# Eight graphs through two mixtures and two graph layers: the order of steps in the four full passes, computed or written out

**Trace summary.** One profiled execution on the slowest core, in us unless ns is written; L12 is line 12 of the kernel. 1 busy time (PEld: TensorE's weight loads), 2 busy tenths in 40 slices (PEclk: granted clock), 3 DMA queues, 4 the chain that ended last, 5 costly groups with the idle time before them and its releaser, 6 DMA issues.

```text
span 2943.4 us, 44320 instructions
## 1 busy us (share of the span) xinstructions
PE 2104.0 (71%) x13857; PEld 1211.6 (41%) x13857; DVE 1789.5 (61%) x5240; ACT 1348.5 (46%) x2490; POOL 1123.5 (38%) x1207
## 2 busy tenths in 40 slices
PE   0012713757879886988698877978699879987796
PEld 0011511524446543654355434544465446434243
DVE  5236146676668756885588666966687356337503
ACT  1002512425555664555455545556456445633263
POOL 2747646663760377026712673237501100100000
PEclk9985855878899988999899988999899889988798
DMA  6645946753661366226732575246611221121000
GB/s 186 64 69 94 84 75 139 105 87 85 104 112 51 89 105 126 50 66 107 131 56 80 87 136 60 65 95 117 94 46 57 57 58 41 48 51 29 23 1 8
DMA packets 177888, 230.86 MB, mean 78 GB/s; under 512 B 27327, under 2 KB 123996, under 8 KB 177628
## 3 DMA queue, kind: packets, MB, share of 16 engines
q0 software_dynamic: 33536, 68.75, 23.4%
q1 hardware_dynamic: 144092, 159.02, 19.1%
HBM read 183.76 MB, written 43.52 MB: 77 GB/s over the span
## 4 chain that ended last, share of the span: by engine, by line
PE 32%; DVE 31%; issue 17%; DVEq 5%; ACT 4%; DMA 4%; POOL 4%; SPq 2%; POOLq 0%; ACTq 0%
DVE tmp L1339 10%; PE PA L1695 5%; PE PY L1709 5%; PE PA L1698 5%; PE PH L1646 3%; PE PA L1674 3%; POOL G L905 3%; PE PY L1663 2%; DVEq L973 2%; DVE score L1023 2%; DVE top L1027 2%; DMA HB<-xs_dram 2%; DVE G L1055 2%; DVE res_f L1240 2%; SPq L857 2%
## 5 line engine op out<-in xcount | busy, mean ns | idle before, releaser
L905 POOL DMA_INDIRECT G<-table,slot_idx x792 | 831.8, 1050 | 260.0 <-issue 256.9
L1339 DVE CUSTOM_DVE_ANT_0 tmp<-PA,mask 128x1024 bf16<-128x1024 f32 x512 | 626.6, 1224 | 121.7 <-issue 121.6
L1493 ACT ACTIVATE HB<-PA 128x1024 f32<-128x1024 f32 x512 | 499.5, 1021 | 374.9 <-PE PA L1698 373.8
L1695 PE MATMUL PA<-QS,KS 99*128 99x512 bf16 x1024 | 414.9, 405 | 97.9 <-DVE tmp L1157 38.7
L745 POOL TENSOR_TENSOR pool_pad<-pool_pad 1x1 f32<-1x1 f32 x143 | 27.3, 202 | 1045.6 <-DMA ys_dram<-HB 583.5
L1698 PE MATMUL PA<-identb,mask 128*128 128x128 bf16 x4096 | 418.4, 227 | 0.0
L1674 PE MATMUL PA<-KS,QS 96*128 96x512 bf16 x1024 | 334.7, 416 | 102.5 <-DVE MX L1339 79.7
L1698 PEld LDWEIGHTS PA<-identb,mask 128*128 128x128 bf16 x4096 | 334.3, 102 | 139.0 <-issue 26.7
L1709 PE MATMUL PY<-HB,VS 128*32 128x512 f32 x2048 | 288.3, 637 | 0.2 <-ACT HB L1493 0.2
L741 DVE MEMSET dve_pad<- 1x1 f32 x668 | 39.2, 59 | 367.5 <-DMA G<-table,slot_idx 227.3
L1646 PE MATMUL PH<-W_sb,XT 128*128 x368 | 215.5, 673 | 33.9 <-ACT HB L1475 18.2
(11 more groups left out here) (200 smaller groups left out, 3072.4 us busy)
## 6 DMA issues: line engine op xcount, KB each, us to landing
adjm<-in_adj SPq DMA_DIRECT2D x64, 512.0 KB
adj_sb<-in_adj SPq DMA_DIRECT2D x40, 512.0 KB
G<-table,slot_idx POOLq DMA_INDIRECT x792
parts<-in_adj SPq DMA_DIRECT2D x24, 512.0 KB, 6.5
HB<-xs_dram SPq DMA_DIRECT2D x48, 256.0 KB, 6.3
ys_dram<-HB SPq DMA_DIRECT2D x48, 256.0 KB, 2.3
parts_dram<-parts SPq DMA_DIRECT2D x16, 768.0 KB, 4.0
QS<-parts_dram SPq DMA_DIRECT2D x96, 128.0 KB, 5.7
```

Source lines behind the costliest of these rows:

```text
L905: pool.indirect_dma_start(G[:, t % 2, s, :], None, table, bass.IndirectOffsetOnAxis(slot_idx[:, t, s:s + 1], axis=0), bounds_check=ROWS - ...
L1339: ins = dve.tensor_tensor_reduce(out=junk, in0=psum(ps, step)[:, :], in1=mask[:, t, :], scale=1.0, scalar=LOWEST, op0=ALU.add, op1=ALU.max ...
L1493: act.activation(HB[:, kc % 2, 2 * pr:2 * pr + 2, :], psum(ps, key)[:, :].rearrange("p (h q) -> p h q", h=2), ACT.Exp, scale=float(D) ** - ...
L1695: pe.matmul(o, KS[0:SROWS + PARTS, h, kc * P:(kc + 1) * P], QS[0:SROWS + PARTS, h, half[qh]], start=True, stop=False)
```

**Old kernel.**

| | before |
|---|---|
| median of 3 runs | 2926.72 us (2921.91 to 2933.09) |
| profiled execution: time, span | 2945.09 us, 2943.4 us |
| PE busy | 2104.0 us (71%) |
| DVE busy | 1789.5 us (61%) |
| ACT busy | 1348.5 us (46%) |
| POOL busy | 1123.5 us (38%) |
| chain that ended last | PE 32%, DVE 31%, issue 17%, DVEq 5%, ACT 4%, DMA 4%, POOL 4% |

**Reference program.**

```python
x = x + gnn(adj, layernorm(x))              # max over the first 25 neighbours, then a 256x128 product, relu
x = x + mixture0(layernorm(x))              # 8 experts 128 -> 512 -> 128, gelu, the best 2 of 8 per node
x = x + attention(layernorm(x), adj)        # 8 heads of 16, masked by adj, softmax over 1024 nodes
x = x + mixture1(layernorm(x))              # 6 experts 128 -> 128 -> 128 -> 128, relu, the best 2 of 6 per node
```

**Patch.**

`COURSE`, `Plan`, `planned` and `schedule` go. In their place stands `ORDERS`, a text for each kind of pass, and `written`, which splits it into steps. The texts of the first four and last four passes hold the order that the placement gave; the text "whole", used by the four full passes, is another order of the same steps. The instructions of a step and the waits between steps are as they were.

```diff
-COURSE = { ... }
...
-def schedule(att, unit, near, load, ahead):
...
+ORDERS = {
...
+    "whole": """
+        load_adj.0 load_mask.0 shift take gT gnn lnv.2 sq.2 ln.2 st.0.0.0 deg.0 class.0 load_res st.0.0.1 gnn_add
+        av.0.0.0 st.0.0.2 av.0.0.1 find.0 qT qk.0 sp.0 st.0.0.3 av.0.0.2 st.0.0.4 av.0.0.3 lnv.1 st.0.0.5 av.0.0.4
+        st.0.0.6 qk.1 sp.1 sq.1 av.0.0.5 load_adj.1 st.0.0.7 av.0.0.6 load_adj.2 st.0.1.0 av.0.0.7 st.0.1.1 ln.1 t0
+        deg.1 av.0.1.0 st.0.1.2 lg0 cha.0 ex.0 av.0.1.1 fina.0.0 class.1 find.1 load_adj.3 st.0.1.3 av.0.1.2 st.0.1.4
+        deg.2 av.0.1.3 st.0.1.5 av.0.1.4 finb.0.0 finc.0.0 class.2 rank dest st.0.1.6 find.2 deg.3 gather.0 pmax.0
+        av.0.1.5 st.0.1.7 class.3 av.0.1.6 st.1.0.0 av.0.1.7 st.1.0.1 av.1.0.0 st.1.0.2 fina.0.1 gather.1 av.1.0.1
+        st.1.0.3 find.3 load_adj.4 deg.4 load_adj.5 av.1.0.2 st.1.0.4 class.4 av.1.0.3 st.1.0.5 av.1.0.4 finb.0.1
+        find.4 finc.0.1 st.1.0.6 av.1.0.5 st.1.0.7 av.1.0.6 deg.5 chb.0 st.1.1.0 pmax.1 class.5 av.1.0.7 projt.0
+        mask.0 st.1.1.1 find.5 load_adj.6 deg.6 wt.0 wc.0 av.1.1.0 st.1.1.2 stack.0 class.6 load_mask.1 av.1.1.1
+        st.1.1.3 av.1.1.2 st.1.1.4 projm.0 av.1.1.3 find.6 st.1.1.5 av.1.1.4 st.1.1.6 fina.1.0 load_adj.7 gather.2
+        proja.0 pmax.2 finb.1.0 s.0.0 s.0.1 s.0.2 s.0.3 mask.1 load_mask.2 av.1.1.5 st.1.1.7 finc.1.0 s.1.0 s.1.1
+        deg.7 s.1.2 av.1.1.6 scatter class.7 s.1.3 mask.2 av.1.1.7 v fina.1.1 b.0 ba.0 finb.1.1 gather.3 finc.1.1
+        load_mask.3 s.2.0 s.2.1 projt.1 projm.1 proja.1 xs.0 lnv.3 s.2.2 xs.1 xT.0 up.0 up.1 ut.0 stack.1 xT.1 s.2.3
+        mask.3 load_mask.4 s.3.0 s.3.1 sq.3 up.2 ut.1 s.3.2 s.3.3 dn.0 up.3 gather.4 ut.2 dn.1 up.4 ln.3 s.0.4 s.0.5
+        t1 xs.2 pmax.3 pmax.4 ut.3 dn.2 r1 up.5 ut.4 s.0.6 s.0.7 dn.3 xT.2 up.6 lg1 sm s.1.4 s.1.5 ut.5 dn.4 up.7 ut.6
+        dn.5 find.7 smx u1.0 ye.0 s.1.6 up.8 ys.0 s.1.7 xs.3 u1.1 u2.0 ut.7 s.2.4 s.2.5 dn.6 up.9 ut.8 cha.1 dn.7 xs.4
+        s.2.6 s.2.7 xT.3 up.10 ut.9 dn.8 s.3.4 ex.1 up.11 ut.10 s.3.5 s.3.6 s.3.7 ye.1 dn.9 up.12 gather.5 mask.4
+        load_mask.5 s.4.0 ut.11 dn.10 up.13 ut.12 pmax.5 dn.11 xT.4 up.14 chb.1 s.4.1 s.4.2 u1.2 gather.6 ut.13 dn.12
+        s.4.3 up.15 wt.1 wc.1 s.4.4 s.4.5 b.1 ba.1 y1.0 s.4.6 s.4.7 mask.5 again ye.2 ys.1 ys.2 ut.14 load_mask.6
+        dn.13 up.16 ut.15 dn.14 up.17 ut.16 dn.15 pmax.6 ye.3 s.5.0 s.5.1 acc1.0 u2.1 u1.3 y1.1 acc1.1 u2.2 gather.7
+        pmax.7 xs.5 xT.5 up.18 ut.17 dn.16 s.5.2 s.5.3 up.19 ut.18 dn.17 s.5.4 s.5.5 up.20 ut.19 s.5.6 s.5.7 dn.18
+        up.21 mask.6 load_mask.7 s.6.0 s.6.1 ys.3 u1.4 y1.2 acc1.2 ut.20 dn.19 ye.4 ys.4 s.6.2 s.6.3 u2.3 up.22 s.6.4
+        ut.21 s.6.5 dn.20 u1.5 s.6.6 s.6.7 y1.3 acc1.3 u2.4 load_x mask.7 s.7.0 u1.6 s.7.1 ut.22 dn.21 dn.22 ye.5
+        s.7.2 y1.4 acc1.4 ys.5 s.7.3 lnv.0 u2.5 s.7.4 collect.0 u1.7 y1.5 u2.6 acc1.5 sq.0 u1.8 y1.6 u2.7 acc1.6 s.7.5
+        u1.9 ln.0 store_x collect.1 y1.7 u2.8 u1.10 y1.8 acc1.7 s.7.6 s.7.7 acc1.8 u2.9 u1.11 y1.9 mparts u2.10 acc1.9
+        y1.10 u2.11 y1.11 acc1.10 acc1.11 store mT mc mix.0 mix.1
+    """,
...
+def written(order):
+
+    return [tuple(int(w) if w.isdigit() else w for w in name.split(".")) for name in ORDERS[order].split()]
...
-        self.steps = schedule(att, unit, near, load, ahead)
+        self.steps = written(order)
...
-            passes.append((g, Pass(state, *parts_of)))
+            order = {-4: "first rows", -3: "first search", -2: "first mixture", -1: "first scores", GRAPHS - 4: "no rows left",
+                     GRAPHS - 3: "no search left", GRAPHS - 2: "no mixture left", GRAPHS - 1: "last"}.get(g, "whole")
+            passes.append((g, Pass(state, order, *parts_of)))
```

More of the change, by code:

```diff
@@ L59 @@
 BANKS = {"A": 2, "H": 2, "Y": 2}
[L61 to L70, removed]
[4 rows of a table removed]
[L75 to L78, removed]
-}
@@ L81 @@
[L81 to L100, removed]
@@ L103 @@
[L103 to L207, removed]
-        p.gate(("v",), last_av, ("qT",))
-        p.chain([("stack", 0), ("stack", 1)])
-        p.gate(("stack", 0), ("sp", 1), ("st", 1, 0, TILES - 1) if att else None)
-        p.gate(("stack", 1), ("st", 1, 1, TILES - 1) if att else None)
-        line = [("load_mask", 0)]
[L213 to L218, removed]
-            line += [("s", t, h) for h in range(GH if t < HTILES else HEADS)]
-            if t == HTILES - 1:
-                line += [("s", early, h) for early in range(HTILES) for h in range(GH, HEADS)]
-        if att:
-            p.gate(("mask", 0), ("fina", 0, 1))
-            p.gate(("mask", HTILES), ("finc", 1, 1))
-        p.gate(("s", 0, 0), ("stack", 0), ("gnn_add",) if near else None)
-        p.gate(("s", 0, GH), ("stack", 1))
-        p.threads.append(line)
-        p.chain([("s", TILES - 1, HEADS - 1), ("mparts",), ("mT",), ("mc",)])
-        p.threads[-1].pop(0)
-    if att:
-        line = []
-        for k in range(N1 + 2):
-            if k < N1:
-                line.append(("u1", k))
-            if 2 <= k <= N1 + 1:
-                line.append(("y1", k - 2))
-                p.gate(line[-1], ("u2", k - 2))
-            if 1 <= k <= N1:
-                line.append(("u2", k - 1))
-                p.gate(line[-1], ("u1", k - 1))
-        p.threads.append(line)
-        line = [("acc1", k) for k in range(N1)]
-        for k in range(N1):
-            p.gate(("acc1", k), ("y1", k))
-        p.gate(("u1", 0), ("t1",), ("sp", 1) if unit else None)
-        p.gate(("y1", 0), ("ba", 1))
-        line.append(("store",))
-        p.gate(("store",), ("acc1", N1 - 1))
-        p.threads.append(line)
-    if load:
-        p.threads.append([("gather", t) for t in range(TILES)])
-    if near:
-        p.threads.append([("scatter",), ("collect", 0), ("collect", 1)])
-        p.gate(("scatter",), ("dest",), ("gather", 1) if att and load else None)
-        p.gate(("collect", 0), ("pmax", TILES - 2) if load else None)
-        for q in range(QUADS):
-            p.gate(("xs", q), ("scatter",), ("xT", q - 2) if q >= 2 else last_av)
-            p.gate(("xT", q), ("xs", q), ("lg0",), ("up", HTILES * (q - 1) - 1) if q >= 2 else None)
-            p.gate(("ye", q), ("dn", min(HTILES * (q + 1), BLOCKS) - 1), ("ys", q - 2) if q >= 2 else None)
-            p.gate(("ys", q), ("ye", q))
-            p.gate(("collect", 0), ("ys", q))
-        p.threads.append([("xs", q) for q in range(QUADS)])
-        p.threads.append([("ye", q) for q in range(QUADS)])
-        p.threads.append([("ys", q) for q in range(QUADS)])
-        blocks = [("xT", 0)]
-        for j in range(BLOCKS + 2):
-            if j < BLOCKS:
-                if j % HTILES == HTILES - 2 and j // HTILES + 1 < QUADS:
-                    blocks.append(("xT", j // HTILES + 1))
-                blocks.append(("up", j))
-                p.gate(("up", j), ("xT", j // HTILES))
-            if 1 <= j <= BLOCKS:
-                blocks.append(("ut", j - 1))
-                p.gate(("ut", j - 1), ("up", j - 1))
-            if j >= 2:
-                blocks.append(("dn", j - 2))
-                p.gate(("dn", j - 2), ("ut", j - 2))
-        p.threads.append(blocks)
-        p.threads.append([("mix", 0), ("mix", 1)])
-        for h in range(2):
-            p.gate(("mix", h), ("collect", h), ("ba", 0))
-        if att:
-            p.gate(("ln", 3), ("scatter",))
-        if unit:
-            p.gate(("mparts",), ("dn", BLOCKS - 1))
-    return p
@@ L291 @@
-EMPTIES = {"ye": lambda step: ("yb", step[1]), "acc1": lambda step: ("y1", step[1]),
-           "fina": lambda step: ("av", step[1], step[2]), "finc": lambda step: ("ctx", step[1], step[2]),
-           "proja": lambda step: ("proj", step[1]), "cha": lambda step: ("lg0",) if step[1] == 0 else None,
-           "sm": lambda step: ("lg1",), "wc": lambda step: ("wT", step[1]), "gnn_add": lambda step: ("gnn",),
-           "ba": lambda step: ("b", step[1]), "sp": lambda step: ("qk", step[1]), "mc": lambda step: ("mT",)}
@@ L296 @@
-LATER = {"yb", "y1", "av", "ctx", "proj", "lg0", "lg1", "wT", "gnn", "b", "qk", "mT"}
-def schedule(att, unit, near, load, ahead):
-    p = planned(att, unit, near, load, ahead)
-    heads = [0] * len(p.threads)
-    free_at = {"PE": 0.0, "ACT": 0.0, "DVE": 0.0, "POOL": 0.0, "SP": 0.0}
-    ended, s = {}, []
-    line_of = {name: [] for name in BANKS}
-    waiting = {}
-    tmp_taken = False
-    def tried(step):
-        now = max([ended[g] + (LANDING if g[0] in ON_POOL else 0.0) for g in p.gates.get(step, [])], default=0.0)
-        mine = [(name, key) for name, key, much in signals(step) if name in BANKS]
-        for name in BANKS:
-            n = len([1 for k in mine if k[0] == name])
-            for place in range(len(line_of[name]) - 2, len(line_of[name]) - 2 + min(n, 2)):
-                if place >= 0:
-                    key = line_of[name][place]
-                    if key in waiting:
-                        return None
-                    now = max(now, ended_bank[key])
```

(43 more changed lines are left out.)

122 lines of the change are left out of this document (added), and 4 rows, old and new, of the table COURSE.

**Outcome.** The kernel now needs 3.4% less time.

| | before | after |
|---|---|---|
| median | 2929.9 us (2921.91 to 2935.46, 4 runs) | 2829.86 us (2826.48 to 2835.71, 4 runs) |
| ratio | | 0.9663, 95% interval 0.9633 to 0.9692 |
| span of the profiled execution | 2943.4 us | 2833.9 us |
| the four full passes (first `st.0.0.0` to the next pass's) | 675.5 to 1922.7: 1247.2 us | 669.0 to 1815.2: 1146.2 us |

The medians differ by 100 us. The two traces differ by 109.5 us: 101 of them lie in the full passes, 2 in the draining passes behind them (1020.7 and 1018.7 us), and 6.5 in the filling passes ahead of them (675.5 and 669.0 us).

What follows compares the result with a forecast made beforehand. No engine was taken as full, TensorE nearest to setting the pace (255 of 309 us); 11 us a pass, 44 in four, less some 2 a pass for new waits, left 36: 2927 - 36 = 2891, predicted 2890 us, between 2845 and 2930.

Steps and rivals of the forecast that it cites:

- three waits of TensorE: In the four full passes: waits for `dest`, `mparts` and the maxima's transfer shrink by 5 + 3.5 + 2.5 = 11 us a pass.
- 6.7 us a pass at the sorting: `st` waits for `dest` to empty ring A's bank; `find.1` earlier and `rank` directly before `dest` save about 5 us.
- 4.2 and 2.6 us about the row maxima: Waits for `mparts` at pass end and the maxima's transfer at the next pass's start; 3.5 and 2.5 us saved.
- new waits: In the full passes, `class.0` directly behind `deg.0` or `qk.0` behind `qT` may take back some 2 us a pass.
- those three moves: `rank` directly before `dest`; `y1` steps between `mparts` and `mT`; `gT` and `gnn` ahead of `st.0.0.0`: 11 us a pass.
- three `y1` steps between `mparts` and `mT`: At the pass's end, TensorE steps said to cover most of the 4.2 us wait, counted as 3.5 us.
- The 6.1 us wait for the sorted rows stays: TensorE's 6.1 us wait was to remain, since `xs.0` still follows the last `av`.
- The strongest way to the other side: Late `find.7`, `gather.7`, `pmax.7`, `collect` delay pass end and next start: 8 us a pass, about 2960 us; slower 0.13.
- The clock: Nothing added for TensorE's clock in the full passes, already 0.92 there.

**Why the prediction was wrong.**

The direction was right, the size was not: 2890 us was forecast with a range down to 2845, and 2829.86 us was measured, a gain of 100 us instead of 36. In the four full passes, the only ones that changed, TensorE stood still for 140 us instead of 226, and its matmuls took some 12 us less at a granted clock of 0.95 instead of 0.92.

**The step that failed** is the reckoning of the whole gain as three waits of TensorE: 6.7 us a pass at the sorting, 4.2 and 2.6 us about the row maxima, taken as 11 us a pass and 44 in all, less 8 for new waits. It failed twice.

First, it gave nothing for the new places of the neighbour search on VectorE, and counted the late ones only as a possible loss. They are the main cause, told below, and that is why the forecast was too small.

Second, the three waits are no price. They did shrink as forecast, from 55.9 to 7.6 us in the four passes. But with those three moves alone they shrank nearly as far, to 8.9 us, and the kernel took 2935.2 us, only 7 us less than the kernel before beside it (ratio 0.9977, interval 0.9965 to 0.9989): TensorE waited for other things instead, 25.4 us for exponentials instead of 10.4, and 18.2 us instead of 9.9 for the copy of a read-out group. The sum took a wait of an engine in a common list for time that is free once the wait is gone; the next steps in the list were not ready either. What the three moves are worth within the written order, where more room is behind them, was not tried. That the direction came out right owes little to this sum. (The prediction also counted three `y1` steps between `mparts` and `mT`; the written order has two, with two `u2` steps. The wait is gone all the same.)

**The main cause** is the place in the common list at which VectorE meets steps of the neighbour search: above all `find.7`, the last search for neighbours, and `pmax.3` to `pmax.7`, the maxima over gathered rows. VectorE takes its steps in the order of the list. A `pmax` whose gathered rows have not landed, or a `find` ahead of a score or a read-out, holds up the steps behind it; a score not yet read keeps one of the two PSUM banks of ring A, and TensorE stops. The written order takes `find.7` and `pmax.3` out of attention's last group and spaces the later `pmax`, so that VectorE's waits for gathers fall from 54.3 to 18.8 us in the four passes.

With only these two steps put back into attention's last group the kernel took 2891.8 us, a ratio of 0.9846 to the kernel before (which took 2939 to 2942 us beside this and the runs below) instead of 0.9663: more than half of the gain was gone. With all six moved ahead within the part behind attention it took 2969.4 us, a ratio of 1.0098: all of the gain, and 29 us more. In that last kernel one `pmax` waited 11.4 us for its gather, and TensorE 24.3 us in the same 36 us for scores; over the four passes TensorE's waits for scores were 147.6 us, against 44.9 in the written order.

In the kernel before, the early places show under other names, since its waits for scores not yet read are 30.3 us in the four passes (18.6 at `st`, the scores for the exponentials, and 11.7 at `s`), less than the 44.9 after. There attention's last division stood right behind `pmax.3`, and TensorE waited 18.9 us for it; after, that wait is gone.

Of the 22.3 us a pass by which the stretch from the third of attention's four read-outs to the first expert matmul became shorter (58.0 to 35.7), those two steps account for 10.3 (46.0 with them put back). The transfers told of below took 6 from it in the order of before. The rest was not taken apart. Three more searches, `find.4` to `find.6`, some 3.8 us of VectorE each, left that stretch too, to earlier places, and a part of TensorE's own work went elsewhere (busy 35.3 us in it before, 25.6 after).

The Trainium skill, PSUM — Partial Sum Buffer, in its section on engine and sequencer instructions, says that VectorE's queue is strictly first in, first out, and that matmuls start in program order. For VectorE the trace agrees: a score that TensorE had finished at 1134.9 was taken up at 1161.2, behind that `pmax`.

**But the place is not enough by itself.** With the written order only up to the first transposed block of sorted rows, and behind it the order of before, the kernel took 2918.2 us (ratio 0.9901). With the six steps as late as in the written order besides, it took 2920.2 us (0.9938), no better. What else in the written order makes the late place pay is not shown; it has its score steps early and in pairs there, where the order of before has them one by one between the expert steps, but what that is worth with nothing else changed was not tried. Either half of the change alone (search steps or all the rest) gave 3023.7 and 3060.8 us, slower than before (1.0278 and 1.0399), though there other waits came in as well. The written order behind that block with the order of before ahead of it gave 2929.3 us (0.9958). The gain is that of a combination, and can't be split into parts that add up.

**"The 6.1 us wait for the sorted rows stays"** was wrong. The prediction looked at what the transfer waits for, and not at what stands ahead of it on SyncE's queue: twelve other transfers, which the written order has behind it. The wait fell to 0.6 us. That move alone made the kernel 11 us faster (0.9963, interval 0.9942 to 0.9984); it took 6 us from the stretch where it acts, and later stretches gave part back.

**The strongest way to the other side** was that late `find.7` and `pmax.7` would make the pass end waiting for the collected rows, for 8 us a pass. No wait of VectorE for collected rows is left in the four full passes after, and the end of the second pass became shorter (37.0 to 31.5 us). Lateness of these steps is part of the gain, as the run with `find.7` and `pmax.3` put back shows; of `pmax.7` alone no run tells.

**The clock** was given nothing, on the ground that it was 0.92 already; some 12 of the 101 us came with its rise to 0.95.

**What to carry to other kernels.**

Where every engine walks one list, look on the engine that feeds the bottleneck's banks for long steps and for steps that wait for slow transfers, and ask what stands directly behind them in the list: that may cost more than any wait that the bottleneck shows by name. A table of waits is not a list of savings; take a few of them away alone before adding them up. And an order is one thing: parts of a better order may be slower than the old one, so test it by undoing small pieces of it, with the pass cut into stretches to see where the time is given back. Where a cut falls between steps that have changed places, look first whether the same work lies on both sides of it.

**What was not expected of the hardware.**

A transfer of 256 KB behind twelve of 128 KB on the same queue landed 10.6 us after its issue, and 6.1 us when it went first. And stillness went with a lower clock of TensorE: in the 36 us in which it was busy for 11.6, the granted clock was 0.59 of full speed, a mean between its levels of 1.2 and 2.4 GHz, where the same stretch of the written order, 11.5 us with 9.4 busy, had 1.00.
